# A one-core decoder layer: small loads later, x's mean ahead of its scales, gamma applied on GpSimd, new instruction orders

**Profile.** How to read it: one execution, slowest core, us unless ns; L and a number is a source line. 1 busy time by engine, 2 the same in 40 slices (tenths; PEclk the granted TensorE clock), 3 DMA queues, 4 the chain that set the end, 5 groups by cost and what they waited for, 6 DMA issues and landing times.

```text
span 129.8 us, 2710 instructions
## 1 busy us (share of the span) xinstructions
PE 118.7 (91%) x1029; PEld 95.7 (74%) x1029; DVE 106.7 (82%) x327; ACT 58.4 (45%) x158; POOL 40.9 (32%) x54
## 2 busy tenths in 40 slices
PE   0099999999997998999999999999999999999991
PEld 0085898778686976797878898766758888888890
DVE  0638596699799989879798899999986985999982
ACT  0645988999532477298024812104655531010000
POOL 8030072399999960123402223003212020000000
PEclk9999999999999999999999999999999999999999
DMA  4999994000000000000000000001101001001102
GB/s 108 268 290 404 305 386 127 5 0 3 5 0 0 5 0 0 5 0 0 5 0 0 5 0 0 3 0 40 45 0 40 0 0 40 3 0 45 40 0 81
DMA packets 8108, 7.34 MB, mean 57 GB/s; under 512 B 2312, under 2 KB 7968, under 8 KB 7968
## 3 DMA queue, kind: packets, MB, share of 16 engines
q1 hardware_dynamic: 7632, 7.07, 16.5%
q10 hardware_dynamic: 464, 0.10, 0.4%
HBM read 6.12 MB, written 1.05 MB: 55 GB/s over the span
## 4 chain that ended last, share of the span: by engine, by line
PE 86%; DVE 7%; DMA 4%; ACTq 1%; ACT 0%; issue 0%
PE low L1366 28%; PE high L1366 19%; PE low L1420 6%; PE high L1376 4%; DMA w_ctx<-in_L_xattn_W_k 4%; PE high L1455 4%; DVE probs L874 4%; PE high L1472 3%; PE high L1437 3%; PE low L1437 3%; PE high L1483 3%; PE high L1413 2%; PE high L1465 1%; DVE qk L862 1%; PE low L1371 1%; PE low L1455 1%
## 5 line engine op out<-in xcount | busy, mean ns | idle before, releaser
L974 DVE SCALAR_TENSOR_TENSOR acc<-low,gate_x,acc 128x256 f32<-128x256 f32 x44 | 20.5, 479 | 1.1 <-PE low L1366 0.8
L874 DVE TENSOR_TENSOR probs<-low,dec 128x1024 f32<-128x1024 f32 x16 | 19.0, 1217 | 2.3 <-PE low L1420 2.2
L1366 PE MATMUL low<-w_e_hi,h3T_hi 128*128 128x512 f32 (+1 forms) x52 | 16.3, 394 | 0.0
L1366 PE MATMUL low<-w_e_hi,h3T_lo 128*128 128x512 f32 (+1 forms) x52 | 15.4, 378 | 0.0
L1366 PE MATMUL low<-w_e_lo,h3T_hi 128*128 128x512 f32 (+1 forms) x52 | 15.4, 377 | 0.0
L386 POOL TENSOR_TENSOR w_e_lo<-w_e,w_e_hi 128x512 fp32r<-128x512 f32 x8 | 11.0, 1388 | 4.6 <-ACT w_e_hi L523 4.6
L1366 PEld LDWEIGHTS low<-w_e_lo,h3T_hi 128*128 128x128 f32 x52 | 9.5, 188 | 2.0
L1366 PEld LDWEIGHTS low<-w_e_hi,h3T_lo 128*128 128x128 f32 x52 | 9.5, 188 | 2.0
L1366 PEld LDWEIGHTS low<-w_e_hi,h3T_hi 128*128 128x128 f32 x52 | 8.6, 189 | 1.4 <-issue 0.3
L1420 PE MATMUL low<-qx,kT 32*128 32x256 f32 x128 | 9.2, 400 | 0.4 <-DVE probs L874 0.4
L422 POOL TENSOR_TENSOR x<-x,mean 128x512 f32<-128x512 f32 x4 | 4.2, 1039 | 13.5 <-DVE eps_sim L901 9.7
(11 more groups left out here) (172 smaller groups left out, 294.6 us busy)
## 6 DMA issues: line engine op xcount, KB each, us to landing
w_e<-in_L_ffn_We SPq DMA_DIRECT2D x2, 1024.0 KB, 9.5
xin<-in_x SPq DMA_DIRECT2D x4, 256.0 KB, 6.7
dec<-in_decay SPq DMA_DIRECT2D x1, 1024.0 KB, 8.7
out<-acc SPq DMA_DIRECT2D x8, 128.0 KB, 1.7
w_qkv<-in_L_attn_Wq SPq DMA_DIRECT2D x1, 256.0 KB, 3.3
w_qkv<-in_L_attn_Wk SPq DMA_DIRECT2D x1, 256.0 KB, 5.2
w_qkv<-in_L_attn_Wv SPq DMA_DIRECT2D x1, 256.0 KB, 5.5
cin<-in_ctx SPq DMA_DIRECT2D x1, 256.0 KB, 5.9
```

Source lines behind the costliest of these rows:

```text
L874: ve.tensor_tensor(probs[:, t, i, :], low[:, 2 * i:2 * i + 2, :].rearrange("p a n -> p (a n)"), dec[:, i, :], ALU.mult).then_inc(s_scores_ ...
L974: ve.scalar_tensor_tensor(out=acc[b % 2][:, t, :], in0=bank(n)[:, (e % 2) * D:(e % 2 + 1) * D], scalar=gate_x[b % 2][:, t, e:e + 1], in1=a ...
L1366: mm = pe.matmul(dst, a[:, c, a_cols], w[:, c, b_cols], start=(n == 0 and c == 0), stop=(n == 2 and c == KC - 1))
```

**Timings so far.**

- measured: 132.17 us median, 131.48 to 133.4
- profiled execution: 131.99 us, span 129.8 us
- granted TensorE clock: 1.000 over the span
- TensorE (PE) busy: 118.7 us, 91%
- VectorE (DVE) busy: 106.7 us, 82%
- ScalarE (ACT) busy: 58.4 us, 45%
- GpSimd (POOL) busy: 40.9 us, 32%
- chain that ended last: PE 86%, DVE 7%, DMA 4%
- cin (context) load: issued at 2.75 us, 5.9 us to landing
- x_stats(1): two BATCH_NORM_STATS2, two BATCH_NORM_AGGREGATE: 0.74 and 0.30 us
- x_low(0): 0.69 us, from 10.24 us

**Reference program.**

```python
x = x + attn(layernorm(x))        # q, k, v = x @ Wq, Wk, Wv; rotary on q and k; 16 heads of 16,
                                  # decayed linear attention in two chunks of 128 rows; rms norm; @ Wo
x = x + xattn(layernorm(x), ctx)  # as below
x = x + ffn(layernorm(x))         # 8 experts, top 2 by a router, softmax of the two as gates

def xattn(p, k_v):
    kv = k_v @ W_k.T + b_k                       # (4, 256, 64)
    out = einsum('bij,bjd->bid', p, kv)
    sim = einsum('bid,bjd->bij', out, kv) * scale
    mu, var = mean(sim, -1), var(sim, -1)
    sim = (sim - mu) * rsqrt(var + EPS) * ln_gamma + ln_beta
    return softmax(sim, axis=-1)
```

**Change tried.** Loads: w_ctx and b_ctx move from ScalarE's queue to the sync queue, behind x(3); the context (cin) moves behind the decay table; gamma and beta move behind the experts' weights. x_stats is cut in two: it now ends with the negated mean, and x_scales computes the reciprocal variance and the epsilon. kvS loses its half with gamma, similarity multiplies 256 columns, ScalarE scales the same columns that it squared, and GpSimd multiplies each tile by gamma (sim_gamma) ahead of sim_beta. The context's products move behind x(0)'s and x(1)'s projections on TensorE. The lists of all engines are in a new order, with new banks. The core of the diff, the orders cut to their start:

```diff
-        kvS = four("kvS", [2 * DC, 2, T])
+        kvS = four("kvS", [2 * DC, T])
...
             for n in range(3):
                 load_w(n)
-            sp.dma_start(cin[:].rearrange("p b t d -> p (b t) d"), ctx.rearrange("b (t p) d -> p (b t) d", p=P)).then_inc(s_ctx, 16)
             load_x(1)
             sp.dma_start(cst[:, C_COS:], consts[:, C_COS:]).then_inc(s_cst, 16)
             load_x(2)
             sp.dma_start(dec[:], decay.rearrange("p (a n) -> p a n", a=2)).then_inc(s_decay, 16)
+            sp.dma_start(cin[:].rearrange("p b t d -> p (b t) d"), ctx.rearrange("b (t p) d -> p (b t) d", p=P)).then_inc(s_ctx, 16)
             load_x(3)
+            for t in range(TILES):
+                sp.dma_start(w_ctx[:, t * DC:(t + 1) * DC], w_k).then_inc(s_wx, 16)
+            for t in range(TILES):
+                sp.dma_start(b_ctx[t * DC:(t + 1) * DC], b_k.rearrange("(p a) -> p a", a=1)).then_inc(s_bx, 16)
...
-            def kv_gamma(b):
-                gp.tensor_tensor(kvS[b][:, 1, :], kvS[b][:, 0, :], gam[:], ALU.mult).then_inc(s_kv_gamma, 1)
...
+            def sim_gamma(b, t):
+                gp.tensor_tensor(z[b % 2][:, t], z[b % 2][:, t], gam[:], ALU.mult).then_inc(s_sim_gamma, 1)
...
             act.dma_start(cst[:, 0:P], consts[:, 0:P]).then_inc(s_ident, 16)
-            for t in range(TILES):
-                act.dma_start(w_ctx[:, t * DC:(t + 1) * DC], w_k).then_inc(s_wx, 16)
-            for t in range(TILES):
-                act.dma_start(b_ctx[t * DC:(t + 1) * DC], b_k.rearrange("(p a) -> p a", a=1)).then_inc(s_bx, 16)
...
             def sim_scale(b, t, n):
-                act.activation(z[b % 2][:, t], bank(n)[:, T:], ACT.Copy, scale=sim_rs[b % 2][:, t:t + 1]).then_inc(s_sim_scale, 1)
+                act.activation(z[b % 2][:, t], bank(n)[:, 0:T], ACT.Copy, scale=sim_rs[b % 2][:, t:t + 1]).then_inc(s_sim_scale, 1)
...
             def x_stats(b):
                 moments(stats1[b % 2], mv1[b % 2], xin[b])
+                ve.tensor_scalar(nmean[b % 2][:], mv1[b % 2][:, :, 0], -1.0, None, ALU.mult).then_inc(s_x_stats, 1)
+
+            def x_scales(b):
                 ve.tensor_scalar(var1[b % 2][:], mv1[b % 2][:, :, 1], LN_EPS, None, ALU.add).then_inc(s_step, own.tick())
                 after(own.n)
                 ve.reciprocal(inv1[b][:], var1[b % 2][:])
-                ve.tensor_scalar(nmean[b % 2][:], mv1[b % 2][:, :, 0], -1.0, None, ALU.mult)
-                ve.tensor_scalar(eps_rms[b][:], var1[b % 2][:], RMS_EPS, None, ALU.mult).then_inc(s_x_stats, 1)
+                ve.tensor_scalar(eps_rms[b][:], var1[b % 2][:], RMS_EPS, None, ALU.mult).then_inc(s_x_scales, 1)
...
             dve.wait_ge(s_x[0], 16)
             x_stats(0)
+            dve.wait_ge(s_x_stats, 1)
+            x_scales(0)
+            x_centre0()
             dve.wait_ge(s_w_qkv_high, 1)
             w_qk_low(0)
-            dve.wait_ge(s_x_stats, 1)
-            x_centre0()
             dve.wait_ge(s_w_qkv_high, 2)
             w_qk_low(1)
+            dve.wait_ge(s_x[1], 16)
+            x_stats(1)
             dve.wait_ge(s_x_high, 1)
             x_low(0, 4)
...
-                    mm = pe.matmul(bank((n0, n1)[t]), pkvT[b % 2][half, :], kvS[b][half, :, :], start=True, stop=True)
+                    mm = pe.matmul(bank((n0, n1)[t])[:, 0:T], pkvT[b % 2][half, :], kvS[b][half, :], start=True, stop=True)
...
-            pe.wait_ge(s_wx, 32)
             pe.wait_ge(s_ident, 16)
-            w_ctx_T(4)
-            keep_clock(3, 0)
+            warm_up(3, 4)
+            keep_clock(2, 0)
             pe.wait_ge(s_x_centre0, 1)
-            pe.wait_ge(s_w_ctx_out, 1)
             x_T(0, 4)
-            pe.wait_ge(s_ctx, 16)
-            ctx_T(5)
-            keep_clock(1, 0)
-            pe.wait_ge(s_ctx_out, 1)
-            kv_product(6)
+            keep_clock(5, 0)
             pe.wait_ge(s_x_low, 1)
             qk_product(0, 1, 4)
             qk_product(0, 0, 5)
...
```

More of the change, by code:

```diff
@@ L478, in _ @@
             sim_pow(1)
+            pool.wait_ge(s_sim_scale, 3)
+            sim_gamma(1, 1)
+            pool.wait_ge(s_sim_scale, 4)
+            sim_gamma(1, 0)
+            pool.wait_ge(s_x2_var, 2)
+            x2_pow(1)
             pool.wait_ge(s_rms_var, 4)
             rms_pow(3)
-            pool.wait_ge(s_x2_var, 2)
-            x2_pow(1)
+            pool.wait_ge(s_x1_stats, 3)
             pool.wait_ge(s_x1_T, 3)
-            pool.wait_ge(s_x1_stats, 3)
             x1_centre(2)
+            pool.wait_ge(s_sim_var, 3)
+            sim_pow(2)
+            pool.wait_ge(s_sim_scale, 5)
+            sim_gamma(2, 1)
+            pool.wait_ge(s_sim_scale, 6)
+            sim_gamma(2, 0)
             pool.wait_ge(s_x1_stats, 4)
@@ L494, in _ @@
             sim_pow(3)
+            pool.wait_ge(s_sim_scale, 7)
+            sim_gamma(3, 1)
+            pool.wait_ge(s_sim_scale, 8)
+            sim_gamma(3, 0)
             pool.wait_ge(s_x2_var, 4)
@@ L615, in _ @@
             x_high(0, 4)
-            act.wait_ge(s_ctx_T, 1)
-            ctx_out(5)
+            act.wait_ge(s_x_stats, 2)
+            x_centre(1)
+            act.wait_ge(s_x_stats, 3)
+            x_centre(2)
+            act.wait_ge(s_qk_product, 1)
+            qk_out(0, 1, 4)
+            act.wait_ge(s_qk_product, 2)
+            qk_out(0, 0, 5)
+            act.wait_ge(s_x_T, 2)
+            x_high(1, 6)
+            act.wait_ge(s_v_product, 1)
+            v_out(0, 1, 4)
+            v_out(0, 0, 4)
@@ new lines, in _ @@
+            act.wait_ge(s_x_T, 3)
+            x_high(2, 5)
+            act.wait_ge(s_ctx_T, 1)
+            ctx_out(7)
+            act.wait_ge(s_x_stats, 4)
+            x_centre(3)
+            act.wait_ge(s_qk_product, 3)
+            qk_out(1, 0, 6)
+            act.wait_ge(s_qk_T, 2)
+            q_out(0, 1, 0)
+            q_out(0, 0, 0)
+            k_out(0, 0)
+            act.wait_ge(s_w_o_scale, 1)
+            w_o_high()
+            act.wait_ge(s_qk_product, 4)
+            qk_out(1, 1, 4)
@@ L618, in _ @@
+            act.wait_ge(s_v_product, 2)
+            v_out(1, 0, 5)
+            act.wait_ge(s_we[0], 16)
+            w_e_high(0, 1)
+            v_out(1, 1, 5)
+            w_e_high(0, 0)
+            act.wait_ge(s_w_ctx_T, 1)
+            w_ctx_out(4)
+            act.wait_ge(s_we[1], 16)
+            w_e_high(1, 0)
+            act.wait_ge(s_qk_product, 5)
+            qk_out(2, 1, 7)
             act.wait_ge(s_kv_product, 1)
             act.wait_ge(s_bx, 32)
-            kvT_out(0, 6)
-            kvT_out(1, 6)
@@ L675, in _ @@
             act.wait_ge(s_qk_T, 4)
[L676 to L679, removed]
+            q_out(1, 1, 4)
+            act.wait_ge(s_kv_T, 1)
+            kv_out(0, 7)
+            q_out(1, 0, 4)
+            k_out(1, 4)
+            act.wait_ge(s_attend, 2)
+            att_high(0, 6)
+            att_square(0, 6)
+            act.wait_ge(s_kv_T, 2)
+            kv_out(1, 7)
+            act.wait_ge(s_kv_T, 3)
+            kv_out(3, 7)
+            act.wait_ge(s_qk_T, 6)
+            q_out(2, 1, 4)
+            q_out(2, 0, 4)
+            k_out(2, 4)
+            act.wait_ge(s_v_product, 3)
+            v_out(2, 0, 7)
+            v_out(2, 1, 7)
+            act.wait_ge(s_x_T, 4)
+            x_high(3, 7)
+            act.wait_ge(s_attend, 4)
+            att_square(1, 4)
+            att_high(1, 4)
+            act.wait_ge(s_x1_T, 1)
+            x1T_out(0, 5)
             act.wait_ge(s_qk_product, 7)
[L681 to L684, removed]
+            qk_out(3, 1, 6)
+            act.wait_ge(s_pkv_product, 1)
+            pkv_out(0, 5)
             act.wait_ge(s_qk_product, 8)
[L686 to L705, removed]
+            qk_out(3, 0, 7)
             act.wait_ge(s_similarity, 1)
+            sim_square(0, 0, 4)
             sim_square(0, 1, 5)
-            sim_square(0, 0, 4)
             act.wait_ge(s_sim_pow, 1)
@@ L715, in _ @@
             softmax_exp(0, 0)
[L716 to L718 removed]
+            act.wait_ge(s_qk_T, 8)
+            q_out(3, 0, 0)
+            q_out(3, 1, 0)
             act.wait_ge(s_residual2, 1)
             x2_square(0, 1)
+            k_out(3, 0)
             act.wait_ge(s_residual2, 2)
             x2_square(0, 0)
+            act.wait_ge(s_kv_T, 4)
+            kv_out(2, 7)
+            act.wait_ge(s_attend, 6)
+            att_square(2, 6)
@@ L749, in _ @@
-            att_high(3, 0)
-            act.wait_ge(s_residual2, 3)
-            x2_square(1, 0)
-            act.wait_ge(s_residual2, 4)
-            x2_square(1, 1)
+            sim_scale(1, 0, 4)
+            act.wait_ge(s_sim_beta, 3)
+            softmax_exp(1, 1)
+            act.wait_ge(s_sim_beta, 4)
+            softmax_exp(1, 0)
+            act.wait_ge(s_attend, 8)
+            att_square(3, 4)
+            att_high(3, 4)
+            act.wait_ge(s_residual2, 3)
+            x2_square(1, 1)
@@ L1032, in _ @@
             rotate_add(1)
+            dve.wait_ge(s_scores, 1)
```

(249 more changed lines are left out.)

750 lines of the change are left out of this document (307 added, 443 removed).

**Outcome.** Run time went up by 0.91%.

The changed kernel takes 132.7 us (median of 26 executions, 132.18 to 134.34). Its time is 1.0091 times that of the kernel before (95% interval 1.0064 to 1.0118), so it is about 0.9%, or 1.2 us, slower. The median of all 26 executions of the kernel before in the same comparison is higher, 133.43 us, because part of them were disturbed; the ratio leaves those out. The profiled execution took 132.7 us, with a span of 130.9 us against 129.8.

The account below looks back on a forecast made before the run. TensorE was taken to bound the kernel. An earlier start (1.8 us) plus similarity (2.1) minus context products (2.4) gave 1.5 us gained, with 0.4 more from smaller gaps: 130.2 us predicted, range 128.0 to 132.4.

Parts of the forecast that it names:

- TensorE's gaps: TensorE's idle time, 0.83 us in the slice from 40 to 50 us and little elsewhere, may shrink, giving 0.4 us.
- The start: First projection on TensorE, no longer waiting for w_ctx: near 10.4 us instead of 12.18, 1.8 us earlier.
- The context's products: Transposing w_ctx, transposing the context and the context product on TensorE now come behind the projection: 2.4 us back.
- The similarity: TensorE's similarity with half the columns: 0.53 us a batch instead of 1.06, over four batches 2.1 us less.
- The rival: Eight GpSimd gamma passes uncovered on TensorE's path: 7.5 us, about 138.2 us in all; slower by over 2%: chance 0.08.
- The sum: Whole kernel: 1.8 + 2.1 - 2.4 = 1.5 us gained, and 0.4 us from TensorE's gaps.

**Why the prediction was wrong.**

**The main cause.** The changed kernel is slower because its new order lets GpSimd split the experts' weights beside VectorE's passes over SBUF, in a stretch in which VectorE sets TensorE's pace. With these GpSimd passes moved some 10 us later and VectorE's and TensorE's lists left as they are, the kernel took 128.91 us instead of 132.7 (the kernel before: 131.5), a centring of the keys 0.42 us instead of 1.05 to 1.50, and TensorE idled 0.53 us between 20 and 40 us instead of 3.78.

**The step that failed** is the forecast that TensorE's gaps would shrink by 0.4 us, since the scores reach VectorE earlier. They grew from 1.37 to 3.78 us. Its premise, that TensorE bounds the kernel, fails in one stretch: from 30 to 40 us TensorE was busy 6.55 us and VectorE 9.96. The forecast moved the context's work as TensorE's alone, three products of 2.4 us. But VectorE's part of it, the four centrings, moved too, from the stretch of 13.7 to 18.9 us to that of 26.5 to 34.7 us. In the old place VectorE was busy 6.21 and GpSimd 3.25 of 7.8 us (12.2 to 20); in the new one both were full. There they cost 5.1 us instead of 2.0, and the rotation's sum behind them 1.76 us where it takes 0.69 with GpSimd's splitting passes out of the way. The trace of the kernel before had the sign of it: its centrings took 419 ns alone and 840 beside a GpSimd pass, and its rotation's sums between 0.68 and 1.75.

**Is it this order, or any?** In the kernel before, GpSimd's passes met VectorE's too, but TensorE waited little for it, 1.37 us in all. With four of the eight passes moved out of the way there, the kernel took 0.9923 times its time, about 1 us less (0.4 to 1.7), against 3.8 us for all eight in the new order.

**The start** was right in kind and undersized: 1.8 us earlier was forecast, 2.59 came. x(1) landed at 7.64 us and not at 8.65, 4.86 us after its issue at 2.75, where the context's load in the same place had taken 5.9; no run isolates why.

**The context's products** were charged with 2.4 us behind the projection, the price of the start of the kernel. They cost about 1.7 there: 0.44 us for the context's transposes in the chain, 0.2 for w_ctx, 1.06 for the product.

**The similarity** was forecast to save 2.1 us. In the trace a batch fell from 1.06 to 0.63 us, 1.7 in all; with the gamma columns put back into the changed kernel the time rose by 1.95 us. This part of the change works.

**The rival**, GpSimd's gamma passes on TensorE's path at 7.5 us, did not come about in the new order: with them and the 256 columns undone the kernel took 1.95 us more, and TensorE was full in every slice from 40 us to its end. In the old order, with the similarity alone changed, they stood in the chain of the one profiled execution; the four executions took 132.55 to 136.7 us against 131.5, and what the passes cost there is not shown.

**The sum.** The forecast was 1.9 us faster, and the kernel became 1.2 us slower. Start, context and similarity by these rows give 2.59 - 1.7 + 1.7 = 2.6 us gained. The larger gaps take 2.4 of it. That makes 0.2 us faster, and the profiled span is 1.1 longer. Nearly all of the other 1.3 us lies in products that the forecast held constant. Counted from each product's start to the next one's, gaps left out, TensorE's work after the first projection grew from 113.6 to 114.7 us, although context and similarity cancel: the eight transposes of the centred keys went from 0.84 to 1.56 us, the split products from 64.64 to 65.04 and the state products from 1.89 to 2.25, the rest by little either way. One such transpose takes the same in both kernels (a median of 272 and 273 ns), so what changed is how soon the next product starts behind it. Groups of six matmuls differ in the same way with what runs ahead of them: they take 1.59 to 1.60 us in five places of the new chain and in three of the old, and 1.39 to 1.51 elsewhere. No run isolates why. With GpSimd's splitting passes later this work stays (114.5 us), and the kernel is faster than the one before all the same.

**The missed expectations.** A centring with one SBUF tensor and a scalar per partition was expected to be spared, and took a median of 1026 ns, each of the four ending 0.15 us after a GpSimd pass; that kernel took 131.69 us. Without any centring 3 to 4.5 us were expected and the kernel gained only 0.5 (132.2 us): the GpSimd passes met the two small passes behind (1.38 and 1.14 us instead of 0.42 and 0.50), and TensorE's clock fell, which cost 1.55 us. Both say that the meeting is the cause, and not these four passes.

The Trainium skill, page SBUF — State Buffer, section Who interferes with whom, states that VectorE and GpSimd share one pair of SBUF ports, which one instruction holds to its end, and that a VectorE instruction with two SBUF inputs meets a GpSimd instruction that reads SBUF. The traces agree: 0.42 us rises to 1.05 to 1.50, each centring ends 0.28 to 0.29 us after a GpSimd pass of 1.26 to 1.78 us, and passes that read PSUM (0.41 and 1.21 us) stay as they were. The same section of the Trainium skill also says that tensor_scalar can enter, when its operands allow it, a mode that uses both ports, which would explain the 1026 ns; no run here shows which mode the pass was in.

**What to carry to other kernels.**

When work is moved to fill one engine, follow its parts on the other engines too, and price them at the place where they land: here 2.0 us of VectorE's work in a slack stretch became 5.1 us in a full one. Put GpSimd's long SBUF passes where VectorE reads PSUM or waits. The sign is one line with a wide range of durations (415 to 840 ns for one shape), long before it costs anything.

**What was not expected of the hardware.**

- TensorE's granted clock fell to half, 1.2 GHz, in the kernel without the centring, from 36 to 39 us, after TensorE had been idle from 34.1 to 35.8 us. The profiled execution of the changed kernel idled as long twice there (1.8 and 1.7 us) at a granted clock of 1.00. The fall cost 1.55 us on the matmuls behind it. It is not a matter of the kernel alone: the mean clock of that execution, 0.987, is also that of six executions of the changed kernel.
- A VectorE pass with one SBUF tensor and a scalar per partition is stretched beside GpSimd's passes as well, 749 to 1185 ns.
- In the same place of the queue a load of 256 KB landed 4.86 us after its issue as x(1), and 5.9 us as the context; no run isolates why.
